# The fifth column score in four column tiles inside the weighted sums, and the maxima transposed by VectorE

## The edit

The fifth column score of steps 1 to 15 is made by four products of 32 keys each, in column tiles, and stands between the first two key blocks of the weighted sums and the last two; so that on TensorE the order is fourth column score, row scores, half of the sums, fifth column score, other half. The transpose of the maxima goes from TensorE (with a copy out of the bank by VectorE) to a transpose of 32 x 32 blocks by VectorE, right after the split; the store's layout follows. The high and low half of the last hidden piece are made in step 2, no longer in step 0 and ahead of it.

```diff
--- before.py
+++ after.py
@@ -51,7 +51,6 @@
 NU = len(UNITS)
 FREE = [-1, 1, 0, 2, 3]
 VISITS = [(0,), (1, 2), (3, 4)]
-TURN_BANKS = [7] + [4] * (NG - 1)
 VISIT_AT = [{0: 0, 3: 1, 6: 2}] * NG
 
 
@@ -60,7 +59,7 @@
 EARLY = 2
 MDT_AT = {6: (0, 3), 7: (3, 6), 8: (6, 9), 9: (9, MF)}
 ROWS_AT = {10 + 2 * (len(VISITS) * g + v): (g, v) for g in range(EARLY) for v in range(len(VISITS))}
-MAXIMA_EARLY = {17: 0}
+
 BY_ACT = ((3,), (2, 3), (2, 3))
 BUILT = [sum(DC - len(by) for by in BY_ACT[:w]) for w in range(4)]
 BUILT_ACT = [sum(len(by) for by in BY_ACT[:w]) for w in range(4)]
@@ -77,8 +76,10 @@
             DOWN_AT.setdefault((3 * j + step, s), []).append((2 * j + odd, m))
 DOWN_STEPS = 3 * NT // 2
 DOWN_ADDED = {3 * j + a: (2 * j + b - 1, n) for j in range(NT // 2) for a, b, n in ((1, 1, 2), (3, 2, 0))}
-MAXIMA_AT = 3
+
 SUMS_AT = 3
+SUM_PARTS = ((0, 1), (2, 3))
+COLUMN_TILES = 4
 SUMS_BANK = 6
 OUT_BANK = 7
 OUT_AT = {k: [(s, k - DOWN_STEPS, c) for c, s in enumerate((4, 7, 9) if k < NG - 2 else (4, 6, 8)) if k - DOWN_STEPS < TT]
@@ -188,7 +189,7 @@
         maskq = sb("maskq", [P, 2 * QB], BF16)
         negm = sb("negm", [P, 2, NQ])
         mparts = sb("mparts", [P, 2, 2, NQ], FP16)
-        mrows = sb("mrows", [2 * NQ, 2, P], FP16)
+        mrows = sb("mrows", [P, 2, QB], FP16)
         rden = sb("rden", [P, 2, NB])
         ps = ctx.enter_context(nc.psum_tensor("ps", [P, 8, 512], FP32))
         q_dram = nc.dram_tensor("q_parts", [2, D, TOK], FP16, kind="Internal").ap()
@@ -226,7 +227,7 @@
         mrow_st = [sem("mrow_st0"), sem("mrow_st1")]
         mrow_ld = [sem("mrow_ld0"), sem("mrow_ld1")]
         rows_ready, rows_used, m1_ready, mparts_ready = sem("rows_ready"), sem("rows_used"), sem("m1_ready"), sem("mparts_ready")
-        mt_ready, mt_read, cols_ready, exp_ready = sem("mt_ready"), sem("mt_read"), sem("cols_ready"), sem("exp_ready")
+        mrows_ready, cols_ready, exp_ready = sem("mrows_ready"), sem("cols_ready"), sem("exp_ready")
         sel_ready, pv_ready, turned_ready, rden_ready, mean_ready, attnT_ready = (
             sem("sel_ready"), sem("pv_ready"), sem("turned_ready"), sem("rden_ready"), sem("mean_ready"), sem("attnT_ready"))
         o_ready, y_ready, y_out = sem("o_ready"), sem("y_ready"), sem("y_out")
@@ -274,9 +275,8 @@
                         .rearrange("(h d) t -> d h t", d=HD)).then_inc(stack_ld[g % 2], 16)
 
             def load_maxima(g):
-                sp.wait_ge(mt_read, g + 1)
-                sp.dma_start(m_dram[g].rearrange("h r (s q) -> (r s) h q", q=QB),
-                             mrows[:, g % 2, :].rearrange("s (h q) -> s h q", h=GH)).then_inc(mrow_st[g % 2], 16)
+                sp.wait_ge(mrows_ready, g + 1)
+                sp.dma_start(m_dram[g].rearrange("h r (s q) -> (h r s) q", q=QB), mrows[:, g % 2, :]).then_inc(mrow_st[g % 2], 16)
                 sp.wait_ge(mrow_st[g % 2], 16 * (g // 2 + 1))
                 sp.dma_start(qstack[BANDS:ROWS, (g % SLOTS) * GW:(g % SLOTS + 1) * GW].rearrange("r (h x) -> r h x", h=GH),
                              m_dram[g].rearrange("h r x -> r h x")).then_inc(mrow_ld[g % 2], 16)
@@ -387,7 +387,8 @@
                     if m == TAIL and b == 0:
                         for u in range(B * DC):
                             pool.wait_ge(q_out[u], 16)
-                    hidden_low(m, b, P if m < MF - 1 else FL)
+                    if B * m + b < B * MF - 1:
+                        hidden_low(m, b, P if m < MF - 1 else FL)
                 if 2 <= m < NT + 2:
                     nc.gpsimd.tensor_tensor(x_sb[:, m - 2, :], x_sb[:, m - 2, :], bo_sb[:], ALU.add).then_inc(xb_ready, 1)
 
@@ -417,6 +418,8 @@
                 if k < NG:
                     zero_above(k, DIAG[2])
                     zero_above(k, DIAG[3])
+                if k == 2:
+                    hidden_low(MF - 1, B - 1, FL)
 
 
         @block.scalar
@@ -589,7 +592,7 @@
             for k in range(NG):
                 for s in range(NBLK):
                     exponent(k, s)
-                    if k == 0 and s == 5:
+                    if k == 2 and s == 3:
                         hidden_high(MF - 1, B - 1, FL)
 
 
@@ -769,18 +772,18 @@
             def split_maxima(g):
                 dve.wait_ge(rows_used, NU * (g + 1))
                 if g >= 2:
-                    dve.wait_ge(mt_ready, g - 1)
+                    dve.wait_ge(mrows_ready, g - 1)
                 flat = negm[:, g % 2]
                 nc.vector.tensor_scalar(mparts[:, g % 2, 0, :], flat, 1.0 / MROW, None, ALU.mult).then_inc(m1_ready, 1)
                 dve.wait_ge(m1_ready, g + 1)
                 nc.vector.scalar_tensor_tensor(out=mparts[:, g % 2, 1, :], in0=flat, scalar=1.0 / MROW, in1=mparts[:, g % 2, 0, :],
                                                op0=ALU.mult, op1=ALU.subtract).then_inc(mparts_ready, 1)
 
-            def copy_maxima(g):
-                dve.wait_ge(mt_ready, g + 1)
+            def turn_maxima(g):
+                dve.wait_ge(mparts_ready, g + 1)
                 if g >= 2:
                     dve.wait_ge(mrow_st[g % 2], 16 * (g // 2))
-                nc.vector.tensor_copy(mrows[:, g % 2, :], ps[0:2 * NQ, TURN_BANKS[g], 0:P // 2].bitcast(FP16)).then_inc(mt_read, 1)
+                nc.vector.transpose(mrows[:, g % 2, :], mparts[:, g % 2].rearrange("p a s -> p (a s)")).then_inc(mrows_ready, 1)
 
             def turn_sums(g):
                 dve.wait_ge(pv_ready, g + 1)
@@ -819,8 +822,7 @@
                             maxima(g, n)
                         if v == len(VISITS) - 1:
                             split_maxima(g)
-                    if B * m + b in MAXIMA_EARLY:
-                        copy_maxima(MAXIMA_EARLY[B * m + b])
+                            turn_maxima(g)
 
             dve.wait_ge(xb_ready, NT)
             dve.wait_ge(q_ready, B * DC)
@@ -834,8 +836,6 @@
                     add_down(down_added[0])
                 if k > DOWN_STEPS:
                     add_output(k - DOWN_STEPS - 1)
-                if k + 1 < NG:
-                    copy_maxima(k + 1)
                 if rows:
                     maxima(k + EARLY, 1)
                     maxima(k + EARLY, 2)
@@ -850,6 +850,7 @@
                     maxima(k + EARLY, 4)
                 if rows:
                     split_maxima(k + EARLY)
+                    turn_maxima(k + EARLY)
                 if k and k % 2 == 0:
                     turn_means(k // 2 - 1)
             for t in range(TT, NT):
@@ -1019,8 +1020,6 @@
                     pe.wait_ge(stack_ld[g % 2], 16 * COPIES * len(PAIRS) * (g // 2 + 1))
                 if NU * g + FREE[n] > 0:
                     pe.wait_ge(rows_used, NU * g + FREE[n])
-                if g == 1 and n == 2:
-                    pe.wait_ge(mt_read, 1)
                 first, blocks = UNITS[n]
                 bank = 4 * (g < EARLY) + first
                 for a, col in blocks:
@@ -1042,16 +1041,7 @@
                                                     start=False, stop=True, skip_group_check=True)
                 last.then_inc(rows_ready, 1)
 
-            def turn_maxima(g):
-                pe.wait_ge(mparts_ready, g + 1)
-                if g:
-                    pe.wait_ge(exp_ready, NBLK * (g - 1) + MAXIMA_AT)
-                else:
-                    pe.wait_ge(rows_used, NU)
-                nc.tensor.transpose(ps[0:2 * NQ, TURN_BANKS[g], 0:P // 2].bitcast(FP16),
-                                    mparts[:, g % 2].rearrange("p a s -> p (a s)"), ident16[:]).then_inc(mt_ready, 1)
-
-            def scores_by_column(g, s):
+            def scores_by_column(g, s, tiles=1):
                 kc, t = BLOCKS[s]
                 if g == 0 and s == 0:
                     pe.wait_ge(rows_used, NU * EARLY)
@@ -1060,25 +1050,29 @@
                     pe.wait_ge(mrow_ld[g % 2], 16 * (g // 2 + 1))
                 if g or s >= 2:
                     pe.wait_ge(exp_ready, NBLK * g + s - 1)
-                if s == MAXIMA_AT + 1 and g + 1 < NG:
-                    pe.wait_ge(mt_read, g + 2)
                 at_k = (g // GB) * T + kc * P
                 qs = qstack[0:ROWS, (g % SLOTS) * GW:(g % SLOTS + 1) * GW].rearrange("r (h q) -> r h q", h=GH)
-                nc.tensor.matmul(ps[:, 4 + s % 2, :].rearrange("p (h q) -> p h q", h=GH), kstack[:, at_k:at_k + P],
-                                 qs[:, :, t * P:(t + 1) * P], start=True, stop=True).then_inc(cols_ready, 1)
-
-            def weighted_sums(g):
-                pe.wait_ge(exp_ready, NBLK * (g + 1))
-                pe.wait_ge(sel_ready, len(DIAG) * (g + 1))
-                if g:
-                    pe.wait_ge(turned_ready, g)
-                for kc in range(TT):
+                n = P // tiles
+                for i in range(tiles):
+                    last = nc.tensor.matmul(ps[i * n:(i + 1) * n, 4 + s % 2, :].rearrange("p (h q) -> p h q", h=GH),
+                                            kstack[:, at_k + i * n:at_k + (i + 1) * n], qs[:, :, t * P:(t + 1) * P],
```

(23 more changed lines are left out.)

## What the kernel has to compute

```python
xn = layernorm(x)                        # x: 2 x 512 tokens x 512
q = (xn @ wq.T + bq)                     # 32 heads of 16, causal
k, v = xn @ wk.T + bk, xn @ wv.T + bv    # one head of keys and values for all
attn = softmax(q k / sqrt(16), causal) @ v
h = silu(oct_ternary(xn, w_gate)) * oct_ternary(xn, w_up)   # hidden 1366 (here 1360)
out = x + attn @ wo.T + bo + oct_ternary(h, w_down)
```

## Baseline

| | us |
|---|---|
| median of 3 runs | 301.61 (301.44 to 302.02) |
| profiled execution, its own time | 301.53 |
| its span | 299.8 |
| TensorE busy | 293.3 (98%) |
| VectorE busy | 199.8 (67%) |
| ScalarE busy | 177.9 (59%) |
| GpSimd busy | 103.4 (34%) |

### Its profile

The page is one execution under the profiler, slowest core; times in us unless marked ns, Lnnn a source line. Parts: engine busy times, 40 slices in busy tenths (PEclk is TensorE's granted clock), DMA queues, the critical chain, the costliest instruction groups (busy, mean ns, idle before and its releaser), DMA issues.

```text
span 299.8 us, 8585 instructions
## 1 busy us (share of the span) xinstructions
PE 293.3 (98%) x3605; PEld 140.3 (47%) x3605; DVE 199.8 (67%) x398; ACT 177.9 (59%) x301; POOL 103.4 (34%) x144
## 2 busy tenths in 40 slices
PE   8999999999999999998999999999999999999995
PEld 3997444445544444433444444444444444444342
DVE  4778996544456656678787687867886878731134
ACT  1558968975433332585786568656865686556510
POOL 6220015767344444422442324322441244223110
PEclk9999999999999999999999999999999999999999
DMA  7980003456000000002121221222112210110103
GB/s 221 374 295 2 0 2 123 152 174 202 0 2 2 0 3 5 0 4 73 58 56 39 75 73 34 60 61 75 58 37 58 73 57 22 40 38 1 37 35 140
DMA packets 22295, 20.71 MB, mean 69 GB/s; under 512 B 6128, under 2 KB 19184, under 8 KB 22256
## 3 DMA queue, kind: packets, MB, share of 16 engines
q1 hardware_dynamic: 21392, 19.60, 20.9%
q10 hardware_dynamic: 864, 0.56, 0.6%
HBM read 15.69 MB, written 4.46 MB: 67 GB/s over the span
## 4 chain that ended last, share of the span: by engine, by line
PE 94%; DVE 2%; ACT 1%; issue 1%
PE ps L972 26%; PE ps L1067 12%; PE ps L1004 12%; PE ps L1078 12%; PE ps L1094 9%; PE ps L1039 5%; PE ps L880 5%; PE ps L890 5%; PE ps L1031 3%; PE ps L864 2%; DVE negm L765 2%; PE ps L872 1%; ACT mgu L583 1%; PE ps L1051 1%; PE ps L987 1%
## 5 line engine op out<-in xcount | busy, mean ns | idle before, releaser
L765 DVE TENSOR_REDUCE negm<-ps 128x2 f32<-128x512 f32 (+7 forms) x128 | 89.0, 743 | 9.5 <-PE ps L1039 9.4
L972 PE MATMUL ps<-xhl,mgu 128*128 128x512 f16 (+1 forms) x352 | 78.2, 379 | 0.0
L583 ACT ACTIVATE mgu<-ps,escale 128x512 f32<-128x512 f32 x80 | 53.0, 687 | 28.5 <-PE ps L1067 28.3
L583 ACT ACTIVATE early<-ps,escale 128x512 f32<-128x512 f32 x80 | 52.9, 686 | 25.7 <-PE ps L1067 25.5
L1067 PE MATMUL ps<-raw,kstack 66*128 66x512 f16 x160 | 60.4, 383 | 1.0 <-DVE mrows L783 0.4
L972 PEld LDWEIGHTS ps<-xhl,mgu 128*128 128x128 f16 (+1 forms) x352 | 34.2, 100 | 39.5 <-issue 1.5
L1004 PE MATMUL ps<-mdT,hbuf 128*128 128x512 f16 (+1 forms) x176 | 51.8, 379 | 0.0
L399 POOL TENSOR_SCALAR_AFFINE_SELECT mgu<-mgu 128x512 f32<-128x512 f32 x32 | 20.4, 637 | 56.0 <-ACT mgu L583 55.8
L379 POOL TENSOR_TENSOR hbuf<-hid,hbuf 128x512 f16<-128x512 f32 (+1 forms) x22 | 25.7, 1170 | 39.0 <-ACT hbuf L538 39.0
L399 POOL TENSOR_SCALAR_AFFINE_SELECT early<-early 128x512 f32<-128x512 f32 x32 | 20.3, 638 | 48.4 <-ACT early L583 48.2
L732 DVE SCALAR_TENSOR_TENSOR gated<-ps,sig 128x512 f32<-128x512 f32 (+1 forms) x22 | 15.2, 691 | 27.3 <-ACT sig L531 27.2
(11 more groups left out here) (114 smaller groups left out, 301.0 us busy)
## 6 DMA issues: line engine op xcount, KB each, us to landing
raw<-q_parts SPq DMA_DIRECT2D x128, 64.0 KB, 2.4
q_parts<-hbuf SPq DMA_DIRECT2D x8, 256.0 KB, 2.4
out<-x_sb SPq DMA_DIRECT2D x8, 256.0 KB, 2.1
early<-wqT SPq DMA_DIRECT2D x4, 256.0 KB, 6.9
x_sb<-x SPq DMA_DIRECT2D x2, 512.0 KB, 9.2
wo_sb<-woT SPq DMA_DIRECT2D x1, 1024.0 KB, 12.9
raw<-wg SPq DMA_DIRECT2D x1, 680.0 KB, 8.3
raw<-wu SPq DMA_DIRECT2D x1, 680.0 KB, 8.0
```

Source lines behind the costliest of these rows:

```text
L583: nc.scalar.activation(dst, ps[:, 4 + s % 2, :].rearrange("p (h q) -> p h q", h=GH), ACT.Exp, scale=escale[:, 0:1]).then_inc(exp_ready, 1)
L765: last = nc.vector.tensor_reduce(negm[:, g % 2, 2 * a:2 * a + 2], ps[:, bank:bank + 2, col:col + keys], axis=AX.X, op=ALU.max, negate=True)
L972: last = nc.tensor.matmul(ps[0:rows, bank, :], w[:, c, m * P:m * P + rows], xh[:, c, t], start=c == 0 and h == 0, stop=c == DC - 1 and h == 1)
```

## Expected

TensorE was taken to bound the kernel. Gains of 0.8 + 0.4 + 0.15 + 0.3, about 1.6 us, less some 0.4 us for extra instruction pairs, gave 1.2 us: 300.4 us, range 299.5 to 301.8 us.

## Measured

The kernel needs nearly the same time, 0.28% less.

The changed kernel takes 301.11 us (median of 22 runs, 300.13 to 301.98) against 301.80 us of the kernel before (22 runs, 301.44 to 302.72); the ratio is 0.9972, 95% interval 0.9962 to 0.9982. It is faster by 0.28%, or 0.7 us. The profiled execution took 300.92 us, its span is 298.9 us (299.8 us before).

What follows compares the result with a forecast made beforehand.

Steps and rivals of the forecast that it cites:

- off the path: Delayed last halves of the hidden values: they take 0.6 us from ScalarE in the first step, without effect on the time.
- The tiled score: Fifth column score in four column tiles: about as long as the one product's 0.22 us, since tiles run four abreast.
- TensorE bounds the kernel: TensorE is busy 293.3 of 299.8 us, so only its own queue counts; VectorE and ScalarE have slack.
- The transpose in step 0: First step: transpose of the maxima and its copy hold up the fifth column score; removing them gains 0.4 us.
- Between two hidden products: The early transpose of the maxima there, taken off TensorE, gains 0.1 to 0.2 us.
- The transposes of the other steps: Transpose of the maxima before the weighted sums, off TensorE: about 0.06 us in some 13 steps, 0.8 us gained.
- VectorE's transpose replaces its copy: On VectorE, the transpose of the maxima takes the place of the copy out of the bank; no cost summed.
- The 0.4 us set aside for 15 steps: Deduction from the gain: some 0.4 us for four instruction pairs in place of one in 15 steps.
- which TensorE does not need: After the fifth column score, ScalarE gets its tile some 0.6 us sooner; no gain for TensorE.
- The rival: 16-bit products breaking the 32-bit sums drain the array twice, about 0.16 us in 15 steps: near 302.6 us; slower given 0.13.
- The maxima's earlier transfer: Maxima leave for memory earlier, shortening a column score's weight-load wait (once 0.54 us idle); 0.3 us gained over the run.

## Afterwards

### Why the time fell, and where the prediction was right and wrong

The main cause of the gain is the part of the change that was called off the path: the low half of the last piece of the hidden values left the head of GpSimd's queue and is made in step 2. (The attention steps are counted from 0.) Put back alone into the changed kernel, the two last halves, ScalarE's high one and GpSimd's low one, cost 1.13 us (302.11 us for 300.98 us) and left it slower than the kernel before; moved alone, they brought the kernel before from 301.73 to 300.78 us, and GpSimd's half alone did the same (300.74 us). The way it works: GpSimd runs in order, and the low half waited there 7.76 us for ScalarE. Behind it the selects of step 0 piled up and then ran back to back from 134.0 to 137.0 us. Beside them VectorE's two small splits of the maxima took 0.54 and 1.73 us instead of 0.17 and 0.18 us, so that VectorE took the next maxima late (136.96 us instead of 135.47 us), freed the row scores' banks late, and TensorE waited 0.83 us in step 1. Transfers of queries were being issued beside the splits in both kernels (from 134.70 and 134.41 us on), so they are not what slowed them. The Trainium skill, GPSIMD Engine Reference, section Specifications, says that GpSimd shares its interfaces to on-chip memory with VectorE, with contention when a VectorE instruction has two inputs there; the second split has two, and it ended 0.03 us behind the last select, so the traces agree. The first split has one input and was held too: it ended 0.03 us behind the select beside which it began.

The other two parts together brought nothing to the time. VectorE's transposes alone, on top of the moved halves, brought 0.85 us (300.78 to 299.93 us). The tiled score inside the sums, on top of the moved halves, cost nothing while the transposes were TensorE's (300.78 us without it, 300.77 us with it), but with VectorE's transposes it cost 1.1 to 1.2 us (299.93 us without it; 300.98 and 301.11 us with it, in other sets of runs). Only 0.3 us of that lies in the steps; why the two together cost more stays open.

Point by point:

- The time. 300.4 us were forecast, 299.5 to 301.8 us as the range, 62% for faster by over 0.2%; measured were 301.11 us and 0.28% less. The outcome was as forecast, the gain 0.7 us where 1.2 us were summed. That the number came near is in part luck: the moved halves, which the sum had at nothing, brought 0.95 us alone, and the parts that it priced brought nothing together.
- That TensorE bounds the kernel, so that only what the change takes from or adds to its own queue counts. Right as the measure of what pays, wrong as the rule for what can be left out. This was the step that failed: the last halves were priced only as ScalarE's 0.6 us off the path, without asking what GpSimd and VectorE do behind them, and TensorE's 0.83 us wait for VectorE, in the waits of the profile before, was left without a cause.
- The transpose in step 0, priced at 0.4 us. Right, and worth more: 0.62 us, since its change of shape and its own time go too (1.00 us to 0.38 us from the last row scores to the fifth column score). Between two hidden products it was worth 0.26 us, forecast 0.1 to 0.2 us.
- The transposes of the other steps, priced at 0.06 us in each of 13 steps, 0.8 us. Too much: from the last row scores to the first product behind the sums and the score, steps 1 to 13 are 0.02 to 0.04 us shorter in ten steps and 0.06 to 0.09 us in three, 0.5 us in all. The one step that was read for all is among the three.
- "VectorE's transpose replaces its copy", at no cost. This missed one. The copy stood where VectorE was idle; the transpose (0.21 us) stands ahead of the next step's maxima. Two intervals between the steps' sums grew from 9.43 and 9.44 to 9.63 us, with TensorE 0.18 us idle for VectorE in both of them, and two more grew by 0.15 and 0.07 us; with the transposes back on TensorE the first two were 9.46 and 9.43 us.
- The tiled score. That four column tiles run abreast was right: 0.22 us, as one product, and 2.51 us from the first sum to the next down product before and after. The 0.4 us set aside for 15 steps came nearly true in another place: 0.09 us in each of the four steps where 32-bit output products stand next to the sums. Two 32-bit weight loads (0.30 us together) then follow the change of shape directly, and before, one 16-bit load of 0.10 us did. That ScalarE gets its tile some 0.6 us sooner, "which TensorE does not need", was wrong in one step: in step 1, where two column scores have no down product between them, it is worth 0.22 us (9.15 us to the next sums for 9.37 us). With one score after the sums the kernel was 0.33 us shorter behind the warm-up products, and took 299.93 us: in the whole time the tiles cost about three times the 0.4 us.
- The rival, that products of another width inside the sums drain the array twice, at 0.16 us in 15 steps, for a time near 302.6 us (2.4 us on the forecast would be 302.8 us). Its mechanism fell: the two parts of the sums take 1.53 and 0.76 us, and the unbroken ones took 2.29 us. The Trainium skill, TensorEngine Tiling, section Key Properties, says that a change of tiling mode, not of the tile alone, drains TensorE; the traces agree, as score and sums use the same four tiles and the break adds nothing. The tiles did cost over 1 us of time beside VectorE's transposes, but not there.
- The maxima's earlier transfer, priced at 0.3 us. About right: in the step that was read the idle time of the weight load went from 0.54 to 0.43 us, and the interval between sums that holds it was 10.05 to 10.35 us long in four profiles with the transposes on TensorE, 9.94 to 10.05 us in four with VectorE's.

What stays open: behind the warm-up products the changed kernel's profiles are 1.5 us shorter than that of the kernel before (254.88 and 254.81 us for 256.36 us), but the medians differ by 0.6 to 0.7 us. (The warm-up products are 19 products with which TensorE starts, the same in all kernels.) In the profiled executions 0.6 us of it is in the warm-up products, whose half-rate stretch was longer in both profiles of the changed kernel. Another 0.3 to 0.5 us lies outside the span: the time was 1.69 to 1.81 us longer than the span in 68 executions of kernels that lack the tiles, VectorE's transposes or both, and 1.70 to 3.39 us longer in 46 executions of kernels with both. Three of the eight profiles are of kernels with both. First hidden products stood at 43.38 to 43.91 us in five profiles and at 44.02 to 44.44 us in these three, though the program up to there is the same in all. Whether the later code brings that on, or chance, eight profiles do not tell; what takes the time outside the span, they do not show.

### What to carry to other kernels

An operation that waits at the head of an in-order queue costs more than its own time: look at what piles up behind it, and at what runs slower beside the burst when it comes free. A small instruction that takes several times its usual time on the trace is a place to start, even on an engine that is 67% busy, and a wait of the bounding engine in the list of waits wants a cause before anything is priced. A move to an engine with slack is free only in a place where that engine is idle. And a change of several parts wants each part measured alone and with the others: here one part was worth 0.85 us by itself, and nothing beside another that cost nothing by itself.

### What the runs showed of the hardware beyond that

- Beside GpSimd's selects back to back, VectorE's one-input split, 16 elements a partition, took 0.54 us instead of 0.17 us and ended 0.03 us behind the one select beside which it began. The two-input split behind it took 1.73 us and was held over three selects, to 0.03 us behind the last. Both kernels with the low half in its old place show the same.
- The products of one shape in four column tiles, 66x512 in 16 bits, pass in 0.22 us, as one product of 66x512 in the full array does, in the middle of 32-bit products of the same tiles.
- TensorE's transpose of 128x128 in 16 bits is recorded with 0.23 us and delays the sums behind it, of the same shape, by at most 0.03 us in most steps (1 to 13, in four kernels) and by up to 0.16 us in three of them.
- The same 19 products from 1.24 us on gave way to the next ones at 7.23 to 8.32 us, with a granted clock of 1.00 there: a spread of 1 us between executions before any of the kernel's own work.
